# Cross-attention: the output projection of a head pair moved behind the value products of a later pair

### Which function is being tuned?

```python
q = ln_lat @ Wq                                      # 16 x 256 x (16 heads of 64)
kv = jnp.concatenate([xn, ln_lat], axis=1) @ Wkv     # 16 x 512 keys
weight = jnp.einsum('bhld,bhnd->bhln', q * scale, k * scale)
weight = jnp.where(full_mask[:, None, None, :], weight, neg)
weight = jax.nn.softmax(weight.astype(jnp.float32), axis=-1)
out = jnp.einsum('bhln,bhnd->bhld', weight, v)
out = out.transpose(0, 2, 1, 3).reshape(b, l, heads * dim_head)
return out @ Wout
```

### Which lines change?

In the loop over the slots, the two conditional calls `output` and `values` change places. In even slots from 8 to 18 TensorE now runs scores, values of pair (i-4)/2, output of pair (i-8)/2, where it ran scores, output, values. No instruction is added or left out, and no wait or buffer changes.

```diff
                     elif i == HEADS + 1 and kq[0] in after.values():
                         scores(b + 1, 0)
+                    if i >= 4 and i % 2 == 0:
+                        values(b, (i - 4) // 2)
                     if i == 0:
                         output(b - 1, XC - 2)
                     elif i >= 8 and i % 2 == 0:
                         output(b, (i - 8) // 2)
-                    if i >= 4 and i % 2 == 0:
-                        values(b, (i - 4) // 2)
                     if i in after:
                         after[i](b)
```

### What does the profiler show before the change?

One profiled execution on the slowest core, in us unless ns is written; L12 is line 12 of the kernel. 1 busy time (PEld: TensorE's weight loads), 2 busy tenths in 40 slices (PEclk: granted clock), 3 DMA queues, 4 the chain that ended last, 5 costly groups with the idle time before them and its releaser, 6 DMA issues. The chain is left out here.

```text
span 2584.5 us, 62103 instructions
## 1 busy us (share of the span) xinstructions
PE 2344.0 (91%) x18056; PEld 1956.2 (76%) x18056; DVE 1918.8 (74%) x5340; ACT 1706.9 (66%) x4373; POOL 1031.8 (40%) x1096
## 2 busy tenths in 40 slices
PE   6899999986999999999999999999999479999990
PEld 5777877765777777777777777777776479999990
DVE  6888888884876687668766876687666478887866
ACT  5788888873766576657666766676666266676652
POOL 4445545545323432433243323333341134444424
PEclk9999999997999999999999999999999689999995
DMA  7566555540000000000000000000000376767676
GB/s 201 128 138 138 134 132 132 131 106 26 18 18 17 1 17 17 17 1 17 17 17 1 17 17 17 1 17 17 17 0 9 111 239 225 247 225 247 223 218 203
DMA packets 161046, 224.40 MB, mean 87 GB/s; under 512 B 33921, under 2 KB 127745, under 8 KB 160641
## 3 DMA queue, kind: packets, MB, share of 16 engines
q1 hardware_dynamic: 151008, 202.42, 28.2%
q0 software_dynamic: 9664, 20.53, 2.3%
q10 hardware_dynamic: 224, 0.00, 0.0%
HBM read 140.15 MB, written 24.01 MB: 64 GB/s over the span
## 5 line engine op out<-in xcount | busy, mean ns | idle before, releaser
L1440 ACT COPY x_pt<-x_ptb 128x512 f32<-128x512 f32 x512 | 272.2, 583 | 186.6 <-PE x_ptb L1909 185.9
L1636 DVE CUSTOM_DVE_ANT_0 wox<-x_score,x_mask_add 128x512 f32<-128x512 f32 x352 | 239.2, 683 | 171.7 <-PE x_score L1897 120.5
L1434 ACT ACTIVATE wox<-wox,x_low 128x512 f32<-128x512 f32 x352 | 251.7, 718 | 106.2 <-DVE x_low L1636 102.8
L1337 POOL TENSOR_TENSOR x_k_lo<-x_whole,x_k_hi 128x512 fp32r<-128x512 f32 x128 | 164.6, 1286 | 337.8 <-ACT x_k_hi L1481 336.0
L501 ACT ACTIVATE prob<-prob,low 128x128 f32<-128x128 f32 (+1 forms) x512 | 229.1, 450 | 57.2 <-DVE low L728 57.0
L1926 PE MATMUL x_av<-x_pt,x_vx 128*64 128x256 f32 x2048 | 249.3, 385 | 0.6 <-ACT x_ox_hi L1448 0.6
L1615 DVE COPY x_whole<-x_proj 128x512 f32<-128x512 f32 x192 | 130.7, 686 | 123.5 <-PE x_proj L1827 120.5
L2307 ACT ACTIVATE h_t<-h_bank,b_s 128x256 f32<-128x256 f32 x312 | 130.8, 470 | 107.1 <-PE h_bank L2499 98.8
L1647 DVE TENSOR_SCALAR wox<-wox,x_rden 128x512 f32<-128x512 f32 x352 | 200.4, 611 | 0.6
L2499 PE MATMUL h_bank<-xg_hi,w_hi 128*128 128x256 f32 x624 | 177.7, 285 | 21.8 <-DVE xg_lo L2372 20.4
L1926 PEld LDWEIGHTS x_av<-x_pt,x_vx 128*64 128x64 f32 x2048 | 135.8, 136 | 80.4 <-issue 11.7
(11 more groups left out here) (303 smaller groups left out, 7961.2 us busy)
## 6 DMA issues: line engine op xcount, KB each, us to landing
w_s<-w SPq DMA_DIRECT2D x156, 512.0 KB
k_parts<-k_hi SPq DMA_DIRECT2D x128, 128.0 KB, 2.4
q_parts<-q_hi SPq DMA_DIRECT2D x128, 128.0 KB, 2.4
k_parts<-pos_parts SPq DMA_DIRECT2D x128, 64.0 KB, 2.4
k_parts<-k_lo SPq DMA_DIRECT2D x64, 128.0 KB, 2.4
q_parts<-q_lo SPq DMA_DIRECT2D x64, 128.0 KB, 2.4
w_s<-expert_rows SPq DMA_DIRECT2D x16, 512.0 KB, 4.8
b_s<-b SPq DMA_DIRECT2D x39, 128.0 KB
```

Of the source, the lines that this page charges most:

```text
L1337: pool.tensor_tensor(part_of(n, q_lo, k_lo), whole_of(n), part_of(n, q_hi, k_hi).bitcast(F32), ALU.subtract).then_inc(low_ready.sem, 1)
L1434: nc.scalar.activation(slot, slot, ACT.Exp, bias=low[:, u:u + 1], scale=-1.0, accum_out=den[:, u:u + 1]).then_inc(exp_ready.sem, 1)
L1440: nc.scalar.copy(pt[:, u % PX_RING, :], ptb[u % 2][:, :]).then_inc(pt_taken[u % 2].sem, 1)
L1636: dve.tensor_tensor_reduce(prob_slot(u), score[u % 2][:, :], mask_add[:, :], -X_SCALE, 3.0e38, ALU.add, ALU.min, low[:, u:u + 1]).then_inc ...
```

### What were the times without the change?

| what | value |
|---|---|
| time, median of 3 (lowest to highest) | 2588.51 us (2588.13 to 2593.32) |
| span of the profiled execution | 2584.5 us |
| PE busy over the span | 2344.0 us (91%) |
| PE busy in 1200 to 1300 us, a stretch of the cross phase | 97.70 us of 100.00 |
| DVE, ACT, POOL busy in that stretch | 73.70, 64.72, 36.91 us |
| granted clock of PE in that stretch | 1.00 |
| PE waited for DVE ahead of scores, 700 to 1900 us | 24.8 us in 51 waits |
| PE waited for ACT ahead of transposes, same stretch | 6.5 us in 14 waits |

### Did it help?

About level: a run takes 0.28% less time than it did.

The kernel after takes 2580.84 us (median of 6 runs, 2579.73 to 2585.12), the kernel before 2588.32 us on the same chip (6 runs, 2587.67 to 2593.32). The ratio is 0.9972, 95% interval 0.9961 to 0.9984: 7.5 us or 0.28% faster. The forecast was 2577 us, range 2571 to 2586, faster.

A forecast was written before the change was run, and what follows sets the result against it. TensorE was taken to bound the cross phase. Saving 0.18 us in each of slots 8, 10, 12 and 14, 4 x 16 x 0.18 = 11.5 us, gave 2577 us, 8 in 10 between 2571 and 2586.

The forecast's parts named there:

- TensorE's own order: Cross phase: TensorE, busy 97.70 of 100 us, is held only by its own order, so distances between its starts count.
- The price of a change: Cross phase, TensorE: each change of the shape in which the array is used costs some 0.1 us where it happens.
- The sum for one slot: Slot 8, last score start to second projection start: 3.32 us before, 3.14 after, 0.18 us less.
- What the two last slots bring: Slots 16 and 18: slot 16 should give a little, slot 18 take about as much back, since scores follow it.
- The copy of the values on ScalarE: ScalarE's copy of a pair: later output holds nothing; in slot 18 values come earlier by what output comes later.
- the prediction's way to a slower kernel: Slot 18: copy and exponentials wait 0.91 us for output, shape changes give nothing; 14.6 us more, 2603 us; slower 0.04.

### Why was the prediction right, and where its sum was off?

The kernel became 7.5 us faster (2588.32 to 2580.84 us, ratio 0.9972, interval 0.9961 to 0.9984), inside the range of 2571 to 2586 and 4 us above the 2577 that were forecast. The main cause: TensorE, which sets the time of the cross-attention, loses about 0.18 us with each further change of the shape in which its array is used (full for transposes, projections and output, row halves for scores, column halves for values), and the new order makes three such changes fewer in a pass. A pass went from 86.62 to 86.08 us, 0.54 us or 3 x 0.18 less, and there are 15 to 16 passes.

- **That TensorE's own order is what counts.** It held. It is busy 97.7 of 100 us in the steady stretch, the granted clock is 1.00, and its waits for VectorE and ScalarE ahead of scores and transposes are the same before and after (24.8 and 6.5 us, then 24.2 and 6.5). What it saved in slot 8 was still there at the end of the pass.
- **The price of a change.** The sum for one slot held: 3.32 us became 3.14 from the last scores of slot 8 to the second projection matmul, in start distances as forecast. The prediction's sentence that a change costs some 0.1 us doesn't fit that sum, in which one change fewer gives 0.18; 0.1 is only one of its two parts. About half of the 0.18 is a later start (0.21 us behind the matmul before it where it is 0.12 without a change), half the slow first matmul behind it (0.22 us to the next start where it is 0.12). Read one by one in the kernel before, a change cost 0.19 us from scores to output and out of the column halves, and 0.13 into them. With the new order in slots 8 to 14 alone a pass took 85.91 us, 0.71 less, and the kernel 2577.61 us against 2586.65.
- **That the shape is the cause, and not the waits or the data type.** With the value products made 128 columns wide, and the waits, banks and data types kept (one run for each order), their start moved from 0.21 to 0.12 us behind the output, and the two orders gave passes of 98.33 and 98.30 us: without the column halves the order is worth nothing. The Trainium skill, TensorEngine Tiling (Array Packing), section Key Properties, says that changing the tiling mode, and not only the tile, drains TensorE. By that rule, the trace agrees as far as time is lost at each change, 0.18 us for one more or fewer; that a drain is what takes it no run here shows.
- **What the two last slots bring.** This step failed. The prediction let slot 16 give a little and slot 18 take about as much back, and so took four slots at 0.18 for the whole. Slot 16 gives nothing: it has transposes and not scores ahead, so there are two changes in either order. From its transposes to the second projection start it is 3.77 us before and 3.78 after (timeline of PE, before and then after):

```profile
1316.27 1.03 PE L1909 MATMUL x_ptb<-ident,x_more_probs 128*128 128x128 f32 x8
1320.04 0.28 PE L1827 MATMUL x_proj<-x_keys_lo,x_wq_hi 128*128 128x256 f32 x1
```

```profile
1313.05 1.03 PE L1909 MATMUL x_ptb<-ident,x_more_probs 128*128 128x128 f32 x8
1316.83 0.28 PE L1827 MATMUL x_proj<-x_keys_lo,x_wq_hi 128*128 128x256 f32 x1
```

Slot 18 is followed by scores, not projections, so values, output, scores has one change more than output, values, scores; with the new order there alone a pass took 86.80 us against 86.62 and the kernel 2592.40 us against 2588.05, slower. Slot 18 took 0.18 us a pass back, with nothing from slot 16 against it. So the sum is (4 - 1) x 0.18 = 0.54 us a pass and not 0.72; over 16 passes 8.6 us and not 11.5. The interval of the measured 7.5 us, from about 4 to 10 us, takes in 8.6 and not 11.5.
- **The copy of the values on ScalarE.** It was held that the later output delays nothing, since values come earlier by what output comes later. It held but for the one change of shape. The waits of ScalarE in 700 to 1900 us, before and then after:

```profile
ACT x_ox L1447 <- PE x_av L1926: 40.4, 14, 2.9
```

```profile
ACT x_ox L1447 <- PE x_out_sum L1864: 43.7, 14, 3.1
```

The copy in slot 18 now waits for the output, as the prediction's way to a slower kernel (2603 us) had it, but only (43.7 - 40.4) / 14 = 0.24 us longer and not 0.91, and the changes of shape did give something.

### What carries over to other kernels?

Where TensorE is the limit and some of its matmuls use halves of the array, write down the shapes in the order of issue, through the whole loop and over its turn, and count the changes: one more or fewer made 0.18 us here, and none of those read singly cost less than 0.13. Put operations of one shape side by side, and decide slot by slot: the same swap gained 0.18 us where row halves stood ahead and a full-array operation behind, gave nothing where both were full, and lost 0.18 where the full array stood ahead and row halves behind. Judge such a change by the length of one pass in the trace, from start to start (here 0.54 us of 86.6, steady to about 0.02), since single runs of one kernel differ by as much as the whole effect (13 runs of the kernel before took 2585.05 to 2592.78 us).

### What did the hardware show that was not expected?

- With the value products on the full array they followed each other every 0.22 us, where on column halves two start together every 0.22 us. From their first start to the projection, sixteen took 3.26 us and 1.87. The two halves work side by side: giving them up cost 1.39 us for each head pair even with fewer changes of shape, and 2586.65 us became 2773.86 (one run). The Trainium skill, TensorEngine Tiling (Array Packing), section Key Properties, says that tiles operate independently and can load weights and multiply in parallel; the trace agrees, with 0.22 us for a pair of products in the halves and 0.22 us for one on the full array. The changes of shape are a small price for that.
- A slow matmul is not always a loss. Behind full-array products in plain fp32 the first fp32r projection took 0.31 us to the next start, where 0.12 is plain, but it had started only about 0.03 us behind the last product and not 0.22. From the 15th product to the second projection it is 0.55 us, and 2 x 0.216 + 0.12 is 0.55: in this place the change of data type cost nothing. Behind the column halves the first full-array matmul takes 0.22 us, as the first output matmul behind the scores does (0.23), where both are fp32r: the shape alone gives that figure.
- Single runs mislead at this size: the kernel with the swap in slot 18 alone took 2596.43 us once and 2592.40 as the median of ten further runs, and the profiled run of the changed kernel was only 1.1 us shorter in span than that of the kernel before, with a mean granted clock of 0.83 over 20 us of its last pass.
